# Graph attention masks: two direct mask instructions on VectorE instead of a code byte and two extractions

### What is the reference?

```python
h = relu(layernorm(x))                       # x: 8192 x 256
feat_1 = h @ a[:256]; feat_2 = h @ a[256:]
e = leaky_relu(feat_1 + feat_2.T, 0.2)       # 8192 x 8192
att = where(adj > 0, e, -9e15)
U = softmax(att, axis=1)
prop_u = U @ h                               # first hop
rowsum = sum(U * 0.5 * U, axis=1)
feat = soft_threshold(mix(h, prop_u, h * rowsum))
pu = U @ feat                                # second hop
out = x + mix(feat, pu, rowsum, h0)          # coefficients from temp
```

### What was edited?

The edge byte and the comparison byte (now 0 or 8, before 15 or 16) give mask 1 in one instruction with two tensor operands, `cmp & 8 & edge`. Mask 2 is `(edge & 8) ^ mask 1`, again one such instruction. The code byte is no longer made for each chunk, but only in the 23 chunks whose masks are stored, as `(mask 2 << 1) | mask 1`, ahead of the pack. One comparison of the next chunk stands between the two mask instructions, the others behind them. ScalarE's edge buffer is free after mask 2 of the chunk (before: after the code byte). The factors of the features follow the mask bits, and the unpacking shifts by 0 to 3 instead of 0, 0, 2, 2.

```diff
@@ -86,10 +86,9 @@
 LO = 2.0 ** 11
 STEP_SCALE, STEP_BIAS = 1e30, -200.0
 
-CMP_BASE = 15.0
-M1_BITS, M2_BITS = 0x10101010, 0x08080808
-HOP1_M1, HOP1_M2 = 2.0 ** 10, 2.0 ** 11
-HOP2_M1, HOP2_M2 = 2.0 ** 9, 2.0 ** 10
+MASK_BYTE = 8.0
+MASK_BITS = 0x08080808
+HOP1_M, HOP2_M = 2.0 ** 11, 2.0 ** 10
 
 
 def chunk(c):
@@ -401,7 +400,7 @@
 
             def step_edge(c):
                 if c >= 2:
-                    act.wait_ge(S["code_done"], c - 1)
+                    act.wait_ge(S["mask_done"], 2 * (c - 1))
                 for i in (2 * c, 2 * c + 1):
                     act.wait_ge(adj_in[i % ADJ_SLOTS], 16 * (i // ADJ_SLOTS + 1))
                     act.activation(edge[:, c % 2, i % 2 * (CH // 2):(i % 2 + 1) * (CH // 2)].bitcast(F8),
@@ -609,10 +608,10 @@
             dve.tensor_scalar(pp, rsum, -1.0, 0.0, ALU.mult, ALU.min).then_inc(S["z_done"], 1)
 
             dve.wait_ge(S["exp_done"], 2)
-            dve.tensor_scalar(q1, q, HOP1_M1, None, ALU.mult).then_inc(S["q_done"], 1)
-            dve.tensor_scalar(q1p, qp, HOP1_M2, None, ALU.mult).then_inc(S["q_done"], 1)
-            dve.tensor_scalar(q2, q, HOP2_M1, None, ALU.mult).then_inc(S["q_done"], 1)
-            dve.tensor_scalar(q2p, qp, HOP2_M2, None, ALU.mult).then_inc(S["q_done"], 1)
+            dve.tensor_scalar(q1, q, HOP1_M, None, ALU.mult).then_inc(S["q_done"], 1)
+            dve.tensor_scalar(q1p, qp, HOP1_M, None, ALU.mult).then_inc(S["q_done"], 1)
+            dve.tensor_scalar(q2, q, HOP2_M, None, ALU.mult).then_inc(S["q_done"], 1)
+            dve.tensor_scalar(q2p, qp, HOP2_M, None, ALU.mult).then_inc(S["q_done"], 1)
             dve.wait_ge(S["q_done"], 5)
             dve.wait_ge(S["own_done"], 2 * NXG - 1)
 
@@ -644,35 +643,39 @@
             value(1)
 
 
-            def compare(c):
+            def compare(c, ks):
                 b, g, it, rows, jts = chunk(c)
-                if g == 0:
-                    dve.wait_ge(f1row_in[b % 2], 16 * (b // 2 + 1))
-                for k in range(jts):
+                for k in ks:
+                    if g == 0 and k == 0:
+                        dve.wait_ge(f1row_in[b % 2], 16 * (b // 2 + 1))
                     j = first_tile(c) + k
                     dve.tensor_scalar(cmp[:, c % 2, k * rows:(k + 1) * rows], f1row[:, b % 2, 0:rows], thr[:, j:j + 1],
-                                      CMP_BASE, ALU.is_gt, ALU.add).then_inc(S["cmp_done"], 1)
-
-            def encode(c):
+                                      MASK_BYTE, ALU.is_gt, ALU.mult).then_inc(S["cmp_done"], 1)
+
+            def mask1(c):
                 dve.wait_ge(S["cmp_done"], compares(c + 1))
                 dve.wait_ge(S["edge_done"], 2 * (c + 1))
-                dve.tensor_tensor(code[:, c % 2, :].bitcast(U32), edge[:, c % 2, :].bitcast(U32),
-                                  cmp[:, c % 2, :].bitcast(U32), ALU.bitwise_and).then_inc(S["code_done"], 1)
-
-            def masks(c):
-                dve.wait_ge(S["code_done"], c + 1)
                 if c >= 2:
                     dve.wait_ge(S["mm_done"], c - 1)
-                src = code[:, c % 2, :].bitcast(U32)
-                dve.tensor_scalar(m1[:, c % 2, :].bitcast(U32), src, M1_BITS, None, ALU.bitwise_and)\
+                dve.scalar_tensor_tensor(m1[:, c % 2, :].bitcast(U32), cmp[:, c % 2, :].bitcast(U32), MASK_BITS,
+                                         edge[:, c % 2, :].bitcast(U32), ALU.bitwise_and, ALU.bitwise_and)\
                     .then_inc(S["mask_done"], 1)
-                dve.tensor_scalar(m2[:, c % 2, :].bitcast(U32), src, M2_BITS, None, ALU.bitwise_and)\
+
+            def mask2(c):
+                dve.wait_ge(S["mask_done"], 2 * c + 1)
+                dve.scalar_tensor_tensor(m2[:, c % 2, :].bitcast(U32), edge[:, c % 2, :].bitcast(U32), MASK_BITS,
+                                         m1[:, c % 2, :].bitcast(U32), ALU.bitwise_and, ALU.bitwise_xor)\
                     .then_inc(S["mask_done"], 1)
 
             def pack(c, n):
                 if n >= PK_SLOTS:
                     dve.wait_ge(pk_out[n % PK_SLOTS], 16 * (n // PK_SLOTS))
-                tiles_a, tiles_b = (code[:, c % 2, :].bitcast(U32).rearrange("p (b i x) -> p b i x", b=2, i=2)[:, :, i, :]
+                dve.wait_ge(S["mask_done"], 2 * c + 2)
+                dve.scalar_tensor_tensor(code[:, n % 2, :].bitcast(U32), m2[:, c % 2, :].bitcast(U32), 1,
+                                         m1[:, c % 2, :].bitcast(U32), ALU.logical_shift_left, ALU.bitwise_or)\
+                    .then_inc(S["code_done"], 1)
+                dve.wait_ge(S["code_done"], n + 1)
+                tiles_a, tiles_b = (code[:, n % 2, :].bitcast(U32).rearrange("p (b i x) -> p b i x", b=2, i=2)[:, :, i, :]
                                     for i in range(2))
                 dve.scalar_tensor_tensor(pk[:, n % PK_SLOTS, :, :], tiles_b, 2, tiles_a, ALU.logical_shift_left,
                                          ALU.bitwise_or).then_inc(S["pack_done"], 1)
@@ -690,19 +693,20 @@
                 if d >= 2:
                     dve.wait_ge(S["step_done"], d - 1)
                 src = pk[:, k % PK_SLOTS, rj % 2, :]
-                for i, bits in enumerate((M1_BITS, M2_BITS)):
-                    dve.tensor_scalar(um[:, d % 2, i, :].bitcast(U32), src, bits, None, ALU.bitwise_and)\
-                        .then_inc(S["unpack_done"], 1)
-                    dve.tensor_scalar(um[:, d % 2, 2 + i, :].bitcast(U32), src, 2, bits, ALU.logical_shift_right,
+                dve.tensor_scalar(um[:, d % 2, 0, :].bitcast(U32), src, MASK_BITS, None, ALU.bitwise_and)\
+                    .then_inc(S["unpack_done"], 1)
+                for i in range(1, 4):
+                    dve.tensor_scalar(um[:, d % 2, i, :].bitcast(U32), src, i, MASK_BITS, ALU.logical_shift_right,
                                       ALU.bitwise_and).then_inc(S["unpack_done"], 1)
 
             b_out = 0
-            compare(0)
+            compare(0, range(JG))
             for c in range(NCH1):
-                encode(c)
-                if c + 1 < NCH1:
-                    compare(c + 1)
-                masks(c)
+                ahead = range(chunk(c + 1)[4]) if c + 1 < NCH1 else range(0)
+                mask1(c)
+                compare(c + 1, ahead[:1])
+                mask2(c)
+                compare(c + 1, ahead[1:])
 
                 if c < CPB - CPX and c % CPX == 0:
                     rest(c // CPX + 1)
```

### What did one profiled run look like?

One profiled execution on the slowest core, in us unless ns is written; L12 is line 12 of the kernel. 1 busy time (PEld: TensorE's weight loads), 2 busy tenths in 40 slices (PEclk: granted clock), 3 DMA queues, 4 the chain that ended last, 5 costly groups with the idle time before them and its releaser, 6 DMA issues.

```text
span 1102.9 us, 31095 instructions; the slowest of 8 cores (1093.7 to 1102.9 us)
## 1 busy us (share of the span) xinstructions
PE 819.5 (74%) x12488; PEld 797.9 (72%) x12488; DVE 989.1 (90%) x1771; ACT 609.5 (55%) x467; POOL 503.6 (46%) x608
## 2 busy tenths in 40 slices
PE   1454576755875776586659787988898899999886
PEld 0454576655764776586659787988898899999786
DVE  4996999979987999898988999999999999994766
ACT  2558788756665666565655565555655556630001
POOL 0220000186028403810381756758584738585765
PEclk9999988997988798789879998999999899999999
DMA  6262999999999999999997999999998979951121
GB/s 162 81 225 60 326 336 337 322 318 338 335 337 325 323 335 313 337 331 328 313 326 240 313 346 309 324 296 335 291 334 269 336 240 341 324 189 40 40 92 55
DMA packets 50480, 298.54 MB, mean 271 GB/s; under 512 B 5856, under 2 KB 8992, under 8 KB 16544
## 3 DMA queue, kind: packets, MB, share of 16 engines
q1 hardware_dynamic: 50336, 296.54, 82.5%
HBM read 289.41 MB, written 7.11 MB: 269 GB/s over the span
## 4 chain that ended last, share of the span: by engine, by line
DMA 31%; DVE 31%; PE 16%; ACT 9%; issue 8%; POOL 3%; DVEq 0%; ACTq 0%; SPq 0%; POOLq 0%
DMA adjb<-adj 30%; DVE cmp L653 14%; ACT edge L407 6%; DVE code L659 6%; PE acc L781 4%; PE acc L783 4%; DVE m L669 4%; PE acc L803 3%; PE acc L801 3%; DVE f1row L557 2%; ACT w L416 2%; DVE sums L626 1%; DMA w<-x 1%; DVE sums L636 1%; PE acc L755 1%
## 5 line engine op out<-in xcount | busy, mean ns | idle before, releaser
L801 PE MATMUL acc<-w,m 128*128 128x132 f16 x4096 | 538.1, 229 | 209.8 <-DVE m L669 199.0
L407 ACT ACTIVATE edge<-adjb,small 128x2048 fp8e4<-128x2048 f32 x256 | 508.6, 2002 | 285.0 <-DMA adjb<-adj 256.2
L801 PEld LDWEIGHTS acc<-w,m 128*128 128x128 fp8e4 x4096 | 424.7, 104 | 226.3 <-issue 226.3
L803 PE MATMUL acc<-w,m 128*128 128x132 f16 x4096 | 538.5, 232 | 0.2 <-issue 0.2
L653 DVE TENSOR_SCALAR cmp<-f1row,nodes 128x512 uint8<-128x512 f32 (+1 forms) x768 | 472.9, 684 | 0.0
L803 PEld LDWEIGHTS acc<-w,m 128*128 128x128 fp8e4 x4096 | 414.2, 101 | 0.4 <-issue 0.4
L659 DVE TENSOR_TENSOR code<-edge,cmp 128x1024 uint32<-128x1024 uint32 x128 | 172.9, 1351 | 35.7 <-ACT edge L407 35.1
L888 POOL TENSOR_TENSOR sums<-sums,low 128x528 f32<-128x528 f32 (+1 forms) x12 | 26.9, 2238 | 323.3 <-ACT low L474 323.3
L781 PE MATMUL acc<-w,m 128*128 128x128 f16 x1360 | 156.6, 219 | 2.2 <-issue 2.2
L783 PE MATMUL acc<-w,m 128*128 128x128 f16 x1360 | 156.6, 219 | 0.0
L781 PEld LDWEIGHTS acc<-w,m 128*128 128x128 fp8e4 x1360 | 133.0, 98 | 2.4 <-issue 2.4
(11 more groups left out here) (141 smaller groups left out, 810.5 us busy)
## 6 DMA issues: line engine op xcount, KB each, us to landing
adjb<-adj SPq DMA_DIRECT2D x256, 1024.0 KB, 14.0
w<-x SPq DMA_DIRECT2D x8, 1024.0 KB, 8.8
mask_scratch<-pk SPq DMA_DIRECT2D x23, 256.0 KB, 16.2
pk<-mask_scratch SPq DMA_DIRECT2D x23, 256.0 KB, 2.9
f1row<-f_scratch SPq DMA_DIRECT2D x4, 512.0 KB, 11.3
f1row<-f_scratch SPq DMA_DIRECT2D x8, 256.0 KB, 10.0
xh<-x_own SPq DMA_DIRECT2D x8, 128.0 KB, 9.0
xh<-h_own SPq DMA_DIRECT2D x8, 128.0 KB, 10.2
```

The lines of the kernel that those rows point to most:

```text
L407: act.activation(edge[:, c % 2, i % 2 * (CH // 2):(i % 2 + 1) * (CH // 2)].bitcast(F8), adjb[:, i % ADJ_SLOTS, :], ACT.Sigmoid, bias=step_ ...
L801: pe.matmul(acc[:, i, 0:2 * W], m1[:, c % 2, cs].bitcast(F8), w1[:, j, 0, :], start=first, stop=False, skip_group_check=True)
L803: last = pe.matmul(acc[:, i, 2 * W:4 * W], m2[:, c % 2, cs].bitcast(F8), w1[:, j, 1, :], start=False, stop=final, skip_group_check=True)
```

### How long did it take before?

| what | value |
|---|---|
| time, median of three runs | 1099.39 us (1094.16 to 1099.68) |
| profiled execution, span of its slowest core | 1102.9 us |
| spans of the 8 cores in it | 1093.7 to 1102.9 us |
| VectorE (DVE) busy | 989.1 us, 90% |
| TensorE (PE) busy | 819.5 us, 74% |
| ScalarE (ACT) busy | 609.5 us, 55% |
| GpSimd (POOL) busy | 503.6 us, 46% |
| moved by DMA | 298.54 MB, mean 271 GB/s |

### What was expected?

Transfers bound the other half, VectorE the own chunks. There 17 us less, 32 more, 6 more for overlap and 5 taken up by waits leave about 16 more; 3 less elsewhere: about 1110 us, predicted 1109, 8 in 10 between 1086 and 1126.

### What happened to the run time?

The edit cost 2.4% of the run time.

The changed kernel took 1125.03 us (median of 4 runs, 1124.12 to 1127.01) against 1097.74 us for the kernel before (median of 4 runs): ratio 1.0244, 95% interval 1.0216 to 1.0272, so some 27 us slower. The profiled execution spans 1122.6 us on its slowest core, 1112.4 to 1122.6 us over the eight. The two profiled executions lie 20 us apart on their slowest cores (1102.9 and 1122.6 us), less than the medians of the timed runs.

The account below looks back on a forecast made before the run.

Parts of the forecast that it names:

- the rebuilt code: In the 23 stored chunks, all own chunks, building the code again costs about 1.39 us each, 32 us more.
- the saving of 0.27 us per own chunk: On VectorE, two direct masks (2.78 us) replace code byte and two extractions (3.05 us); 64 own chunks, 17 us less.
- 3 us in the other half: In the chunks bound by transfers, VectorE saves some 10 us, nearly all in their shadow; 3 us counted.
- lost overlap: Mask 1 behind the last comparison and the pack behind the code lose about 0.1 us each time, some 6 us more.
- 5 us of waits to take up: VectorE's waits for edges and matmuls, 12 us in the own chunks, may take up 5 us of the added time.
- The way to the other side: Masks escape GpSimd's slow-down at 1.21 us each, giving about 1088 us; faster by over 0.5% had chance 0.25.
- The later release of the edge buffer: ScalarE's edge buffer comes free about 2 us later in a period of over 12; should cost nothing.

### Why the prediction got the direction and not the size

**The main cause.** The change puts 23 more instructions of two tensor operands and 1024 words on VectorE, all in the own chunks, where VectorE is the bound. With these 23 instructions left out of the changed kernel it ran at 0.9972 of the kernel before (0.9952 to 0.9992), with them at 1.0244 (1.0216 to 1.0272): 2.7%, 30 us of about 1100. The same 23 instructions added to the kernel before, in its old order and with its old masks, made it 1.0224 (1.0187 to 1.026), 25 us slower. In the timeline of the changed kernel the rebuilt code holds VectorE for 1.33 us, 23 times, 31 us.

**What held.** The prediction said that transfers bound the other half and VectorE the own chunks, and that the stored chunks lie in the second. The own chunks grew by 29 us, the median over the cores from the first to the last transfer of packed masks (425 to 454 us), and nothing ahead of them did. It priced the rebuilt code at 1.39 us and 32 us in all; 30 us was measured. That this came so near is in part luck: the price was a mean that holds the slow-down beside GpSimd, while the rebuilt code mostly runs undisturbed, 1.22 us, with a gap of 0.10 us behind it that the price did not have. The prediction said that the two-operand form over 1024 words takes what the code byte took; undisturbed both take 1.22 us.

By the Trainium skill, "VectorE: DVE Perf Modes", section "What auto-detection actually checks", an instruction with two tensor sources gets its faster mode only on 2-byte elements, while one source has a mode for these words. The trace agrees: 1.22 us with two sources over 1024 words, 0.69 us with one.

**The step that failed** is the saving of 0.27 us per own chunk, 17 us in all, worked out as a difference of mean durations (3.05 us for code and extractions, 2.78 us for two direct masks). Without the rebuild the changed kernel was only 3 us faster than before over all 128 chunks. With it, the changed kernel took no less (ratio 1.0244) than the kernel before with 23 such instructions added (1.0224). So the new masks and their order together gave some 3 us (ratio 0.9972, 0.9952 to 0.9992) or nothing, where 17 us and 3 us in the other half, less 1 us net for lost overlap, were forecast. The two pairs of kernels, each with old masks against new ones, show where the 17 us went. In the own chunks (medians over the eight cores; us from the first to the last transfer of packed masks, so busy and idle don't add up exactly):

| kernel | own chunks | VectorE busy | idle | DMA share |
|---|---|---|---|---|
| before | 425.1 | 416.9 | 8.9 | 0.95 |
| new masks, no rebuild | 423.8 | 410.1 | 13.9 | 0.98 |
| before, with 23 such instructions added | 453.2 | 448.7 | 4.9 | 0.89 |
| changed (new masks, rebuild) | 454.0 | 440.8 | 13.5 | 0.88 |

The rows of core 0 for them, in the same order (columns: window, length; busy us of PE, PEld, DVE, ACT, POOL; PEclk, DMA share, GB/s):

```profile
536.40:961.30 424.90, 365.99 (x6065) 360.78 (x6063) 416.16 (x667) 244.18 (x158) 266.76 (x345) 0.96 0.96 311
531.50:954.10 422.60, 367.34 (x6137) 361.98 (x6135) 411.97 (x608) 244.52 (x159) 267.44 (x340) 0.98 0.98 317
538.60:990.10 451.50, 374.32 (x6090) 369.43 (x6088) 447.66 (x690) 243.12 (x159) 253.83 (x340) 0.94 0.89 291
526.10:980.50 454.40, 381.59 (x6148) 375.85 (x6146) 440.81 (x634) 244.33 (x159) 260.87 (x343) 0.94 0.88 297
```

The durations did fall as forecast: eight comparisons and the masks of a chunk add up to 0.27 us less in the first pair and 0.30 us less in the second (means of 560 to 940 us, medians over the cores). But the busy time of VectorE fell by 7 and 8 us only, and its idle time rose by 5 and 9 us.

First, overlap. Each VectorE instruction starts about 0.08 us before the one in front ends, so three lengths count that three times, two lengths twice: 64 x 0.08 = 5 us of the 17. Where nothing disturbs them the masks cost 2.31 us from start to start before and 2.25 us after, 0.06 us less. Mask 1 loses its own overlap too, being right behind the comparison that it needs: 0.08 us in the 41 chunks that aren't stored, 3 us. What is left, about 9 us by this estimate, is near the 7 and 8 us measured.

Second, idle time. The lost overlap was priced at 0.1 us each, 6 us in all, with 5 us of waits to take up. Behind the last comparison the changed kernel also stands still for 0.24 us, 41 x 0.24 = 10 us in the own chunks. This is not shown to be what took the gain: with two of the three waits moved away the gap was 0.10 us, and the time did not fall (1.026, 1.0238 to 1.0283); and the new order alone, with the old masks, moved the time by 0.04%, since 13.6 us of gaps came with 13.9 us less waiting for edges. VectorE waited for something else instead each time. Without the rebuild that can be the transfers, busy 0.98 of the own chunks; with it, at 0.88, what would have taken the gain without the gaps stays open.

**GpSimd** is not what took the gain. While it works, VectorE's instructions take longer: a comparison 615 ns in the mean against 0.48 us alone, a code byte up to 2.30 us against 1.22. With the new masks and no rebuild the untouched comparisons rose from 616 to 636 ns, but with the rebuild they stayed (613 ns with the old masks, 614 ns with the new), and in both pairs the whole slow-down per chunk fell a little, by some 0.1 us (durations less 0.48, 1.22 and 0.69 us). No kernel with a lighter GpSimd was run.

By the Trainium skill, "SBUF — State Buffer", section "Who interferes with whom", a VectorE instruction with two inputs there contends with a GpSimd instruction that reads there, and one in a two-port mode with GpSimd; whoever issues first has the shared ports for the whole instruction. The trace agrees in that one-source and two-source forms both stretch: an extraction took up to 1.77 us against 0.69, a code byte up to 2.42 us against 1.22.

**The way to the other side** took the pack's mean of 0.706 us, barely above its 0.68, as a sign that the form escapes GpSimd. It doesn't: the direct masks lasted up to 2.29 us in the changed kernel, against 1.22 us alone. A pack itself lasted up to 1.10 us in the kernel before. The packs mostly fall where GpSimd stands idle, waiting for a reciprocal that VectorE does after them (12.99 us up to 667 us in the kernel before). Its sum, 40 us less, 28 us more and 3 us from the other half, gives some 1083 us; its 1088 us comes out only with the 6 us of lost overlap counted in, which it does not say.

**The later release of the edge buffer** was said to cost nothing. Without the rebuild ScalarE waited 87 to 196 us for mask 2 over the eight cores, where it had waited 26 to 69 us for the code before, and the kernel was no slower than before. In the changed kernel it waited 252 to 274 us.

Added up: 30 us for the code and 3 us back for all the rest give 27 us. The prediction had 32 us for the code, 1 us net for lost overlap, and 17 and 3 us back, 13 us.

### What carries over to other kernels?

Price a swap of instructions from start to start, and not by durations: durations count each overlap, and an instruction moved right behind the one that it needs opens a gap. Then ask what else stands ready to make the engine wait: here 7 to 8 us less of work came back as 5 to 9 us of idle time. An instruction that only some chunks need still costs its full length if those chunks all lie in the stage that its engine bounds; here 23 of them outweighed 128 shorter mask computations. With two buffers between two engines, the order inside a period can matter more than a gap of some tenths of a us: moving the last mask behind all comparisons removed the gaps and cost 2.1%.

### What did the runs show that was not expected?

An instruction right behind the one that it depends on started later the more waits stood ahead of it, even when the other waits were met long ago. On VectorE the gap was 0.10 us with one wait, 0.17 us with two (the code behind its comparison in the new order) and 0.24 us with three (mask 1 in the changed kernel), where an instruction with nothing to wait for starts 0.08 us before the end. In the changed kernel itself, moving two of mask 1's three waits ahead of the last comparison took the gap from 0.24 to 0.10 us. The line with two waits, from the kernel before in the new order:

```profile
677.11 1.38 DVE L659 TENSOR_TENSOR code<-edge,cmp 128x1024 uint32<-128x1024 uint32 x1 [0.17 <-DVE cmp L653]
```
